# Filler matmuls in the drop box and the preparation, and an earlier second strip of queries and keys in the local attention

## The chip, the cores and the metric

The kernel runs on 1 core of one Trainium2 chip. The metric is the device time of one execution in microseconds (us). A difference of about 0.2% (18 us) is what a measurement of this kernel can tell from no change.

## What is computed

32 images of 64 channels and 56x56 pixels go through four layers in float32:

- L0: attention in windows of 7x7 tokens (4 heads of 16 channels) behind a layer norm, with a projection and a residual, then a second norm, a two-layer network with GELU and a residual.
- L1: every 2x2 patch is averaged; the low part goes through one 64x64 mix, the high part (the rest) through another, each with a batch norm and a PReLU; both are added.
- L2: the drop box. Per image the 38 channels with the largest gates are taken; in each of these a 5x5 box around the largest pixel is set to zero and the rest is scaled up.
- L3: global attention over the 3136 pixels, with queries and keys of 8 channels and values of 64.

```python
pooled = x.mean(axis=(2, 3))
M = sigmoid(w2 @ relu(w1 @ pooled));  T = top_k(M, 38)
out = where(T, x * (1 - in_box(argmax(x), 5)) * lam, x)          # L2
energy = q @ k;  attn = softmax(energy);  out = v @ attn.T + x   # L3
```

## The kernel before

Images are taken two at a time, one on partitions 0 to 63 and one on 64 to 127, so there are 16 pairs, one after the other, each with all four layers in SBUF. The order on each engine is written out by hand; semaphores with counted values join the engines, and each engine runs its instructions in order. PSUM has 8 banks; the program names a bank by its number in `ps[:, bank, ...]`.

**Local attention** (L0) goes through 8 strips of 7 image rows. For a strip, TensorE (PE) makes queries (`queries`, L666, into bank 6), keys (`keys`, L673, into bank 4, or 7 for strip 0), scores in two halves (`scores`, L685, banks 0 to 3), values (`values`, L720, into bank 6), transposes of the probabilities (L731, banks 4 and 5), the weighted sum (`attend`, L743, bank 7) and the projection (L752, bank 6). ScalarE (ACT) takes queries and keys out of PSUM (`queries_out`, L446; `keys_out`, L453), makes the exponentials (`exps`, L490) and takes values (`values_out0`, L484), probabilities (L494) and sums (L499) out. VectorE (DVE) makes, per half, the row maximum (L1063), the subtraction (L1072), the row sum (L1078) and its inverse (L1085). Strip 0's queries, keys and scores are made at the end of the pair before. Since queries and values share bank 6, the queries of strip s+1 wait until ACT has taken out the values of strip s:

```python
def queries(pair, s):
    pe.wait_ge(s_xn, pair * STRIPS + s + 1)
    if s >= 1:
        pe.wait_ge(s_v, pair * STRIPS + s)
```

Then come a norm, the network (L783, L789) and L1 (L794 to L804).

**The drop box** (L2): PE makes two small products (L808 behind the pooled sums L1170; L812), while DVE runs a chain of small steps that finds the largest pixel, the box and the scale (L1189 to L1226). GpSimd (POOL) writes the box (`box`, L384) and DVE applies it to a chunk of 448 pixels (`drop`, L1232).

**The preparation** of L3 goes by 7 chunks of 448 pixels. Per chunk PE makes queries and keys (`queries_and_keys`, L821), values by key (`values_by_key`, L831) and, behind a split of the numbers into three bf16 parts on ACT, DVE and POOL, a stack of the parts (`stack`, L841, banks 2 to 5, rows 0 to 95), which ACT takes out (L551). With that go the first score chunks: `score_chunk` (L860) makes four matmuls that write the four groups of 32 rows of bank 6 or 7, and DVE takes the maximum (`largest`, L1239). There are 56 such chunks before the second pass: 6 in group 0, 8 in each of groups 1 to 6, and 2 at the end. In groups 1 to 6 the preparation steps stand between the chunks. Then DVE splits the maxima (L1278 to L1283), PE spreads them (`shift_rows`, L872), and the **second pass** begins: scores (L882), exponentials on ACT (L602), numerators (L893), pair sums on POOL (L415) and denominators (L904), with the rest of the score chunks (L860) between them. It takes some 315 us of a pair's 556 and is not touched.

Of the kernel before, what the change touches and what calls it, by code (L numbers as in the profile page):

```python
# [29 lines left out]
ACT = mybir.ActivationFunctionType  # L30
X_AXIS = mybir.AxisListType.X

IMAGES, C, H, W = 32, 64, 56, 56
# [3 lines left out]
HD = C // HEADS  # L37
T = WS * WS
STRIPS = H // WS
WIN = W // WS  # L40
DUO = WIN // 2
DUOS = STRIPS // 2
SC = WS * W
UNITS = 2 * STRIPS
TP = 64
# [10 lines left out]
KP = 32 * PARTS  # L56
# [25 lines left out]
def tile_rows(t):  # L82
    return MT if t < TILES - 1 else LAST
# [85 lines left out]
def half_strip(pair, strip, half):  # L169

    return pair * UNITS + strip * 2 + half
# [35 lines left out]
def program(nc, a, out, pairs=PAIRS):  # L207

    es = ExitStack()
    with es:  # L210
        def sb(name, shape, dt=F32):
            return es.enter_context(nc.sbuf_tensor(name, shape, dt))
# [8 lines left out]
        sel32, sel = sb("sel32", [KP, 2, 2, KP]), sb("sel", [KP, 2, 2, KP], BF16)  # L221
# [17 lines left out]
        xc, lv = sb("xc", [128, N]), sb("lv", [128, N])  # L239
        sq = sb("sq", [128, 2, SC])  # L240
        q, k = sb("q", [128, WIN, TP]), sb("k", [128, 2, WIN, T])
        vh = sb("vh", [128, 2, WIN, HEADS, 2, HD])
# [17 lines left out]
        p = sb("p", [128, RING, 2, BQ])  # L260
# [4 lines left out]
        ps = es.enter_context(nc.psum_tensor("ps", [128, 8, 512], F32))  # L265
# [7 lines left out]
        s_xn, s_qmm, s_kmm, s_vmm, s_q, s_k, s_v = map(sem, ("xn", "q_mm", "k_mm", "v_mm", "q_out", "k_out", "v_out"))  # L273
# [150 lines left out]
        def _(act):  # L424
# [37 lines left out]
            for pr in range(pairs):  # L462
# [16 lines left out]
                def values_out0(s):  # L479

                    act.wait_ge(s_vmm, pr * STRIPS + s + 1)
                    for i in range(2):
                        r = slice(TP * i, TP * i + T)
                        last = nc.scalar.activation(vh[r, s % 2, :, :, i, :], ps[r, 6, :].rearrange("p (w h d) -> p w h d", w=WIN, d=HD), ACT.Copy)  # L484
                    last.then_inc(s_v, 1)

                def exps(s, g):
                    act.wait_ge(s_sub, half_strip(pr, s, g) + 1)
                    probs = ex[:, s % 2, g, :, :, 0:T]
                    nc.scalar.activation(probs, probs, ACT.Exp, scale=float(HD) ** -0.5).then_inc(s_ex, 1)  # L490

                def probs_out(s, g):
                    act.wait_ge(s_t, half_strip(pr, s, g) + 1)
                    nc.scalar.activation(pt[:, g, :, :].rearrange("p h (w t) -> p h w t", t=T),  # L494
                                         ps[:, 4:6, :].rearrange("p h (w t) -> p h w t", t=TP)[:, :, :, 0:T], ACT.Copy).then_inc(s_pt, 1)

                def attended_out(s):
                    act.wait_ge(s_av0, pr * STRIPS + s + 1)
                    nc.scalar.activation(o[:, :], ps[:, 7, 0:SC], ACT.Copy).then_inc(s_o, 1)  # L499

                for s in range(STRIPS + 1):
                    if s < STRIPS:
                        exps(s, 0)
                    if s >= 1:
                        probs_out(s - 1, 0)
                    if s < STRIPS:
                        exps(s, 1)
                        values_out0(s)
                    if s >= 1:
                        probs_out(s - 1, 1)  # L510
                    if s + 1 < STRIPS:
                        queries_out(pr, s + 1)
                        keys_out(pr, s + 1)
                    if s >= 1:
                        attended_out(s - 1)
# [96 lines left out]
                for b in range(BLOCKS):  # L612
                    for t in range(TILES):
# [5 lines left out]
                        s = norm_step(b, t - 1)  # L619
# [9 lines left out]
        def _(pe):  # L629
            mm = nc.tensor.matmul  # L630
# [28 lines left out]

            def queries(pair, s):  # L660
                pe.wait_ge(s_xn, pair * STRIPS + s + 1)
                if s >= 1:
                    pe.wait_ge(s_v, pair * STRIPS + s)
                else:
                    pe.wait_ge(s_sq, pair * 2 * STRIPS + STRIPS)
                mm(ps[:, 6, 0:SC], flat(wq), xc[:, s * SC:s * SC + SC], start=True, stop=True).then_inc(s_qmm, 1)  # L666

            def keys(pair, s):
                if s >= 2:
                    pe.wait_ge(s_pt, half_strip(pair, s - 2, 1) + 1)  # L670
                elif s == 0:
                    pe.wait_ge(s_ln, pair * 2 * STRIPS + STRIPS)
                mm(ps[:, 4 if s else 7, 0:SC], flat(wk), xc[:, s * SC:s * SC + SC], start=True, stop=True).then_inc(s_kmm, 1)  # L673
# [23 lines left out]
            for pr in range(pairs):  # L697
# [16 lines left out]
                def values(s):  # L714

                    if s >= 2:
                        pe.wait_ge(s_res, pr * STRIPS + s - 1)
                    for w in range(WIN):
                        for i in range(2):
                            last = mm(ps[TP * i:TP * i + T, 6, w * C:w * C + C], xc[:, s * SC + w * T:s * SC + w * T + T],  # L720
                                      wv[:, :, i, :], start=True, stop=True)
                    last.then_inc(s_vmm, 1)

# [11 lines left out]
                def attend(s, g):  # L735

                    pe.wait_ge(s_pt, half_strip(pr, s, g) + 1)
                    if g == 0 and s >= 1:
                        pe.wait_ge(s_o, pr * STRIPS + s)
                    for w in range(WIN):  # L740
                        for h2 in range(HP):
                            h = 2 * g + h2
                            last = mm(ps[HB * h:HB * h + HB, 7, w * T:w * T + T], vh[:, s % 2, w, h, :, :].rearrange("p i d -> p (i d)"),  # L743
                                      pt[:, g, h2, w * T:w * T + T], start=True, stop=True)
                    if g == 1:
                        last.then_inc(s_av0, 1)

                def project(s):
# [2 lines left out]
                        pe.wait_ge(s_res, pr * STRIPS + s)  # L751
                    mm(ps[:, 6, 0:SC], wproj[:, :, :].rearrange("p i c -> p (i c)"), o[:, :], start=True, stop=True).then_inc(s_pr, 1)  # L752

                for s in range(STRIPS + 2):
                    if 1 <= s < STRIPS:
                        scores(pr, s, 0)
                    if s >= 2:
                        project(s - 2)
                    if 1 <= s < STRIPS:
                        scores(pr, s, 1)  # L760
                    if 1 <= s <= STRIPS:
                        transposes(s - 1, 0)
                    if s < STRIPS:
                        values(s)
                    if 1 <= s <= STRIPS:
                        transposes(s - 1, 1)
                        attend(s - 1, 0)
                    if s + 1 < STRIPS:
                        queries(pr, s + 1)
                        keys(pr, s + 1)  # L770
                    if 1 <= s <= STRIPS:
                        attend(s - 1, 1)
# [3 lines left out]
                for u in range(UNITS + 1):  # L776
                    n1 = pr * UNITS + u
                    if u < UNITS:
                        s = u // 2
# [4 lines left out]
                    if u >= 1:  # L784
                        s, i = (u - 1) // 2, (u - 1) % 2
# [18 lines left out]
                    mm(ps[:, b, 0:GC], wph[:, 0, :], xc[:, c0:e], start=False, stop=True, skip_group_check=True).then_inc(s_hmm, 1)  # L804

                pe.wait_ge(s_pool, pr + 1)
                mm(ps[0:64, 0, 0:1], w1[:, :], st[:, 0:1], start=True, stop=True).then_inc(s_hid, 1)  # L808
                pe.wait_ge(s_hida, pr + 1)
                for i in range(2):  # L810
                    r = slice(32 * i, 32 * i + 32)
                    mm(ps[C * i:C * i + C, 1, 0:C], hidden[r, 0:1].broadcast_to([32, C]), w2[r, :], start=True, stop=True).then_inc(s_zr, 1)  # L812

# [39 lines left out]
                def score_chunk(n):  # L855

                    g, e, i = CHUNKS[n]
                    free_bank("chunk", n)
                    for r in range(0, tile_rows(g), 32):
                        last = mm(ps[r:r + 32, chunk_bank("chunk", n), 0:EC], qst[0:KP, i, g * MT + r:g * MT + r + 32], kst[0:KP, i, e * EC:e * EC + EC],  # L860
                                  start=True, stop=True)
                    last.then_inc(s_e, 1)
# [85 lines left out]
                for c in range(ECN + AHEAD):  # L948
                    e = c - AHEAD

                    def prepare(j):
                        if j == 0 and c + 1 < ECN:
                            queries_and_keys(c + 1)
                        if j in (1, 2) and c < ECN:
                            values_by_key(c, j - 1)
                        if j == 3 and 1 <= c <= ECN:
                            stack(c - 1)

                    if e <= 0:
                        for j in range(4):  # L960
                            prepare(j)
                    if e >= 0:

                        pe.wait_ge(s_stk, (pr * ECN + e + 1) * 4)
                        for j in range(len(GROUPS0[e])):

                            score_chunk(sum(map(len, GROUPS0[:e])) + j)
                            if e >= 1:
                                prepare(j)
                for n in range(CH0 - len(GROUPS0[ECN]), CH0):  # L970
# [378 lines left out]
```

## Time and profile before

| | us |
|---|---|
| median of 3 runs | 8955.06 |
| lowest and highest run | 8954.16, 8970.46 |
| the profiled execution | 8959.69 |
| its span, first to last instruction | 8957.9 |
| mean granted TensorE clock over the span | 0.927 |

Busy shares of the span: PE 89%, its weight loads 46%, DVE 64%, ACT 54%, POOL 44%. Busy time is a mean over stages with different limits, so the rows below are taken from the two stages that the change touches. In a row of a timeline the first number is the start, the second the time from the start to the end of the merged instructions, and the bracket is the idle time of the engine before it, with what ended it.
### The profile page before, as it was taken

What the parts mean: (1) busy time and instruction counts of PE and PEld (TensorE: products, weight loads), DVE (VectorE), ACT (ScalarE), POOL (GpSimd) and SP (SyncE); (2) the same over time, 40 slices, a digit from 0 to 9 for tenths busy, and PEclk for the clock granted to TensorE, in tenths of its full rate; (3) what the DMA queues carried; (4) which work ended last, traced back from release to release, by engine and by line L of the source; (5) the groups of instructions that cost most, each with busy time, mean ns of one, the idle gap of its engine ahead of it and who ended that gap; (6) DMA issues with size and microseconds to landing.
All of it is one profiled execution on the core that took longest, in us unless ns stands there. A gap on an engine that the chain in (4) does not pass through costs nothing.

```text
span 8957.9 us, 241760 instructions
## 1 busy us (share of the span) xinstructions
PE 7989.9 (89%) x105962; PEld 4081.8 (46%) x105962; DVE 5768.0 (64%) x10040; ACT 4812.0 (54%) x9108; POOL 3931.4 (44%) x2309
## 2 busy tenths in 40 slices
PE   5898988979889898998979989799897998979989
PEld 3344444445444354453544535445354453544534
DVE  3665757667576675766757667575665756657566
ACT  3464554545545455564555646555465554655645
POOL 1352544526345263452634526254362543625436
PEclk9898998989989899998998989899898998989989
DMA  0000000000000000000000000000000000000000
GB/s 13 9 9 8 2 9 9 9 8 2 16 2 9 8 2 16 2 9 8 2 16 2 9 8 2 16 2 9 8 2 16 2 9 8 2 16 2 9 1 9
DMA packets 14556, 67.84 MB, mean 8 GB/s; under 512 B 8672, under 2 KB 9408, under 8 KB 9408
## 3 DMA queue, kind: packets, MB, share of 16 engines
q1 hardware_dynamic: 13504, 52.37, 1.6%
q8 instruction: 836, 13.70, 0.7%
q14 instruction: 216, 1.77, 0.1%
HBM read 26.67 MB, written 25.69 MB: 6 GB/s over the span
## 4 chain that ended last, share of the span: by engine, by line
PE 67%; DVE 15%; ACT 7%; issue 6%; POOL 5%; SPq 1%; POOLq 0%; DMA 0%; ACTq 0%; DVEq 0%
PE ps L893 20%; PE ps L860 12%; PE ps L882 10%; PE ps L904 5%; DVE nm L1239 4%; POOL psum L415 3%; DVE nmax L1063 3%; PE ps L789 2%; PE ps L783 2%; DVE ex L1072 2%; PE ps L821 2%; ACT vh L484 2%; PE ps L685 1%; PE ps L666 1%; PE ps L841 1%
## 5 line engine op out<-in xcount | busy, mean ns | idle before, releaser
L1239 DVE TENSOR_REDUCE nm<-ps 128x1 f32<-128x448 f32 x5600 | 3326.8, 621 | 1238.7 <-PE ps L860 1215.6
L415 POOL TENSOR_TENSOR psum<-p 128x896 f32<-128x896 f32 x1344 | 2825.0, 2102 | 2396.3 <-ACT p L602 2396.3
L602 ACT ACTIVATE p<-ps 128x448 f32<-128x448 f32 (+1 forms) x5600 | 2734.6, 541 | 1888.3 <-PE ps L882 1830.5
L893 PE MATMUL ps<-p,vt 128*32 128x448 f32 x22400 | 2749.3, 543 | 7.6 <-ACT acc L609 6.0
L860 PE MATMUL ps<-kst,qst 96*32 96x448 bf16 x21952 | 2289.1, 379 | 108.5 <-DVE nm L1239 107.8
L882 PE MATMUL ps<-qst,kst 99*32 99x448 bf16 x21952 | 1718.8, 356 | 13.2 <-ACT qst L590 13.2
L860 PEld LDWEIGHTS ps<-kst,qst 96*32 96x32 bf16 x21952 | 699.6, 96 | 1244.0 <-DVE nm L1239 536.8
L882 PEld LDWEIGHTS ps<-qst,kst 99*32 99x32 bf16 x21952 | 717.5, 97 | 671.9 <-issue 197.2
L893 PEld LDWEIGHTS ps<-p,vt 128*32 128x32 f32 x22400 | 751.8, 111 | 465.8 <-ACT p L602 118.2
L904 PE MATMUL ps<-psum,ones 128*32 128x224 f32 x10752 | 824.0, 353 | 14.1 <-POOL psum L420 14.1
L378 POOL TENSOR_TENSOR ex<-ex,rden 128x784 f32<-128x784 f32 x256 | 383.3, 1519 | 913.8 <-DVE rden L1085 913.8
L904 PEld LDWEIGHTS ps<-psum,ones 128*32 128x32 f32 x10752 | 377.8, 110 | 447.1 <-issue 357.5
L395 POOL TENSOR_TENSOR za<-za,lowy 128x224 f32<-128x224 f32 x224 | 148.4, 682 | 944.5 <-ACT zr L536 944.5
L1063 DVE TENSOR_REDUCE nmax<-ps 128x16 f32<-128x784 f32 x256 | 248.0, 969 | 468.9 <-PE ps L685 468.9
L490 ACT ACTIVATE ex<-ex 128x784 f32<-128x784 f32 x256 | 223.7, 874 | 502.3 <-DVE ex L1072 502.3
L821 PE MATMUL ps<-y,wqk 128*96 128x448 f32 x224 | 159.3, 804 | 213.9 <-DVE y L1232 191.9
L1289 DVE RECIPROCAL inv<-ps 128x224 f32<-128x224 f32 x112 | 173.7, 1551 | 265.5 <-PE ps L904 265.5
L731 PE MATMUL ps<-c_ident,ex 128*128 128x128 f32 x2048 | 289.1, 287 | 60.1 <-ACT pt L494 59.8
L405 POOL TENSOR_TENSOR parts<-rest,parts 32x448 bf16<-32x448 f32 x112 | 115.5, 1031 | 464.8 <-ACT parts L563 464.8
L685 PE MATMUL ps<-k,q 32*64 32x98 f32 x8192 | 240.9, 264 | 77.7 <-issue 75.3
L523 ACT ACTIVATE hid<-ps,vec 128x392 f32<-128x392 f32 x256 | 148.6, 587 | 249.2 <-PE ps L783 249.0
L731 PEld LDWEIGHTS ps<-c_ident,ex 128*128 128x128 f32 x2048 | 233.3, 147 | 97.9 <-issue 83.8
(188 smaller groups left out, 8356.2 us busy)
## 6 DMA issues: line engine op xcount, KB each, us to landing
x<-in_x SPq DMA_DIRECT2D x16, 1568.0 KB, 6.5
out<-y SPq DMA_DIRECT2D x16, 1568.0 KB, 5.1
vec<-in_qkv_b SPq DMA_DIRECT2D x24, 0.1 KB, 1.5
sel<-in_sel SPq DMA_DIRECT2D x1, 144.0 KB, 2.4
spread<-in_spread SPq DMA_DIRECT2D x1, 128.0 KB, 2.4
wproj<-in_proj_w SPq DMA_DIRECT2D x8, 4.0 KB, 1.6
wfc<-in_fc_w SPq DMA_DIRECT2D x3, 32.0 KB, 2.1
wqk<-in_WqT SPq DMA_DIRECT2D x6, 2.0 KB, 1.9
```

The costliest lines, as they stand in the source:

```text
L378: nc.gpsimd.tensor_tensor(probs, probs, rden[:, g, :, :].unsqueeze(3).broadcast_to([128, HP, 2 * DUO, T]), ALU.mult).then_inc(s_pn, 1)
L415: nc.gpsimd.tensor_tensor(psum2[:, kk % RS, :, :], p[:, 2 * kk % RING, :, :], p[:, (2 * kk + 1) % RING, :, :], ALU.add).then_inc(s_p2s, 1)
L602: nc.scalar.activation(p[0:m, t % RING, i, :], ps[0:m, score_bank(b, t, i), 0:BQ], ACT.Exp).then_inc(s_p, 1)
L685: last = mm(ps[TP * (w % 2):TP * (w % 2) + TP, h, d * 2 * T:(d + 1) * 2 * T], q[r, w, :], k[r, :, w, :], start=True, stop=True)
L731: last = nc.tensor.transpose(ps[:, 4 + h2, d * 128:d * 128 + 128], ex[:, s % 2, g, h2, 2 * d:2 * d + 2, :].rearrange("p i t -> p (i t)"), ...
L821: mm(ps[0:KP, 0, 0:EC], wqk[:, :], y[:, c * EC:c * EC + EC], start=True, stop=True).then_inc(s_qk, 1)
L860: last = mm(ps[r:r + 32, chunk_bank("chunk", n), 0:EC], qst[0:KP, i, g * MT + r:g * MT + r + 32], kst[0:KP, i, e * EC:e * EC + EC], start= ...
L882: last = mm(ps[r:r + 32, score_bank(b, t, i), 0:BQ], kst[:, i, t * MT + r:t * MT + r + 32], qst[:, i, b * BQ:b * BQ + BQ], start=True, sto ...
L893: last = mm(ps[r:r + 32, 4, 0:BQ], vt[:, t, r:r + 32], p[:, t % RING, r // C, :], start=t == 0, stop=t == TILES - 1)
L904: last = mm(ps[32 * r:32 * r + 32, 5, 0:QD], ones32[:, :], psum2[:, k % RS, r // 2, r % 2 * QD:r % 2 * QD + QD], start=k == 0, stop=k == S ...
L1063: v.tensor_reduce(nmax[:, g, :, :], ps[:, 2 * g:2 * g + 2, 0:SC].rearrange("p b (x t) -> p b x t", t=T), X_AXIS, ALU.max, negate=True).the ...
L1239: v.tensor_reduce(nm2[0:m, g, i, e:e + 1], ps[0:m, chunk_bank("chunk", n), 0:EC], X_AXIS, ALU.max).then_inc(s_m, 1)
```

## The change

Two things are changed on PE, with what they need on ACT.

First, fillers: matmuls of the constant `sel` (bf16) with itself, whose results nobody reads. `keep_busy(14)` stands ahead of L808, `keep_busy(64)` behind L812; each of these writes 96 rows and 384 columns of bank 7. `keep_busy_between` stands behind each score chunk of groups 0 to 6 (54 per pair) and writes 384 columns of rows 96 to 127 of bank 2.

Second, the queries and keys of strip 1 are issued ahead of the loop over strips, before the values of strip 0, and ACT takes them out ahead of strip 0's first exponentials. For that the values of strip 0 go to bank 7, the queries of strip 1 lose their wait for the values, and `attend`, which writes bank 7, waits for the values to be out.

```diff
@@ ACT
-  last = nc.scalar.activation(vh[...], ps[r, 6, :]..., ACT.Copy)
+  last = nc.scalar.activation(vh[...], ps[r, 6 if s else 7, :]..., ACT.Copy)
...
+                queries_out(pr, 1)
+                keys_out(pr, 1)
                 for s in range(STRIPS + 1):
...
-                    if s + 1 < STRIPS:
+                    if 1 <= s < STRIPS - 1:
                         queries_out(pr, s + 1)
                         keys_out(pr, s + 1)
@@ PE
             def queries(pair, s):
-                if s >= 1:
+                if s >= 2:
                     pe.wait_ge(s_v, pair * STRIPS + s)
-                else:
+                elif s == 0:
...
-   last = mm(ps[TP * i:TP * i + T, 6, w * C:w * C + C], ...
+   last = mm(ps[TP * i:TP * i + T, 6 if s else 7, w * C:w * C + C], ...
...
                 def attend(s, g):
                     pe.wait_ge(s_pt, half_strip(pr, s, g) + 1)
+                    if g == 0:
+                        pe.wait_ge(s_v, pr * STRIPS + s + 1)
...
+                queries(pr, 1)
+                keys(pr, 1)
                 for s in range(STRIPS + 2):
...
-                    if s + 1 < STRIPS:
+                    if 1 <= s < STRIPS - 1:
                         queries(pr, s + 1)
                         keys(pr, s + 1)
...
+                def keep_busy(count):
+                    for _ in range(count):
+                        mm(ps[0:KP, 7, 0:4 * KP], sel[:, 0, 0, :], sel[...]..., start=True, stop=True)
+                def keep_busy_between():
+                    mm(ps[KP:128, 2, 0:4 * KP], sel[:, 0, 0, 0:32], sel[...]..., start=True, stop=True)
+                keep_busy(14)
                 pe.wait_ge(s_pool, pr + 1)
...
+                keep_busy(64)
...
                             score_chunk(sum(map(len, GROUPS0[:e])) + j)
+                            keep_busy_between()
```

At the start of a pair, PE before (L685 strip 0's scores, L720 its values, L666 and L673 queries and keys of strip 1, L685 its scores, L731 the transposes):

```order
L685 MATMUL ps<-k,q 64x98 x32
L720 MATMUL ps<-wv,xc 49x64 x16
L666 MATMUL ps<-xc,wq 128x392
L673 MATMUL ps<-xc,wk 128x392
L685 MATMUL ps<-k,q 64x98 x32
L731 MATMUL ps<-c_ident,ex 128x128 x8
```

The same place with the change, where the lines are numbered two higher:

```order
L687 MATMUL ps<-k,q 64x98 x32
L668 MATMUL ps<-xc,wq 128x392
L675 MATMUL ps<-xc,wk 128x392
L722 MATMUL ps<-wv,xc 49x64 x16
L687 MATMUL ps<-k,q 64x98 x32
L733 MATMUL ps<-c_ident,ex 128x128 x8
```

The two matmuls of queries and keys have moved ahead of the 16 of the values. On ACT at the same place, before (L446 and L453 take out queries and keys, L490 exponentials, L484 values):

```order
L446 ACTIVATE q<-ps,vec 128x8x49
L453 ACTIVATE k<-ps,kb,c_image 128x392 x2
L490 ACTIVATE ex<-ex 128x16x49 x2
L484 ACTIVATE vh<-ps 49x32x16 x2
L446 ACTIVATE q<-ps,vec 128x8x49
L453 ACTIVATE k<-ps,kb,c_image 128x392 x2
L490 ACTIVATE ex<-ex 128x16x49
```

And with the change:

```order
L446 ACTIVATE q<-ps,vec 128x8x49
L453 ACTIVATE k<-ps,kb,c_image 128x392 x2
L446 ACTIVATE q<-ps,vec 128x8x49
L453 ACTIVATE k<-ps,kb,c_image 128x392 x2
L490 ACTIVATE ex<-ex 128x16x49 x2
L484 ACTIVATE vh<-ps 49x32x16 x2
L490 ACTIVATE ex<-ex 128x16x49
```

The second L446 and L453 now stand ahead of strip 0's two exponentials and its values. The third place is PE in the drop box and group 0 with the change (L810 is L1's last matmul; L816 and L820 are the fillers; L824, L828, L838, L848, L858 and L877 are L808, L812, L821, L831, L841 and L860 of before):

```order
L810 MATMUL ps<-xc,wph 128x448
L816 MATMUL ps<-sel 96x384 x14
L824 MATMUL ps<-st,w 64x1
L828 MATMUL ps<-w,hidden 64x64 x2
L816 MATMUL ps<-sel 96x384 x64
L838 MATMUL ps<-y,wqk 96x448 x2
...
L858 MATMUL ps<-parts,sel 96x448 x4
L877 MATMUL ps<-kst,qst 32x448 x4
L820 MATMUL ps<-sel 32x384
L877 MATMUL ps<-kst,qst 32x448 x4
```

The 64 fillers stand ahead of the first L838 in PE's order, and one filler stands behind every chunk of four L877.

## Rows read from the trace of the kernel before

**Rows 1.** The page: the chain that ended last, shares by line.

```profile
PE ps L893 20%; PE ps L860 12%; PE ps L882 10%; PE ps L904 5%; DVE nm L1239 4%; POOL psum L415 3%; DVE nmax L1063 3%; PE ps L789 2%; PE ps L783 2%; DVE ex L1072 2%; PE ps L821 2%; ACT vh L484 2%; PE ps L685 1%; PE ps L666 1%; PE ps L841 1%
```

**Rows 2.** Waits of PE: total us, times, longest us.

```profile
PE ps L821 <- DVE y L1232: 191.9, 48, 11.5
PE ps L666 <- ACT vh L484: 115.5, 110, 5.4
...
PE ps L872 <- DVE nmp L1283: 33.0, 16, 2.1
```

**Rows 3.** Stretches L808 to L872 of all 16 pairs: length, busy us, PEclk, DMA.

```profile
2470.42:2540.52 70.10, 47.54 (x323) 19.13 (x323) 52.22 (x112) 23.86 (x50) 14.54 (x14) 0.72 0.00 1
...
4665.46:4746.35 80.89, 59.29 (x322) 22.68 (x323) 52.53 (x112) 23.64 (x50) 14.50 (x14) 0.56 0.00 1
...
sum 1237.56, PE 885.00 PEld 344.28 DVE 840.63 ACT 379.54 POOL 231.65; mean PE 55.31 PEld 21.52 DVE 52.54 ACT 23.72 POOL 14.48
```

**Rows 4.** Stretches of the ninth pair: drop box, groups 2 to 4, second pass.

```profile
4666.60:4678.00 11.40, 0.00 (x0) 0.00 (x0) 9.56 (x33) 0.00 (x0) 2.31 (x3) 0.50 0.00 0
4700.00:4724.00 24.00, 22.33 (x112) 8.12 (x110) 12.77 (x23) 8.88 (x19) 3.07 (x3) 0.50 0.00 1
4748.20:4752.90 4.70, 4.70 (x44) 1.57 (x48) 1.25 (x2) 2.12 (x5) 2.08 (x1) 0.50 0.00 0
```

**Rows 5.** Timeline of PE, start of the ninth pair.

```profile
4506.65 0.93 PE L666 MATMUL ps<-xc,wq 128*128 128x392 f32 x2
...
4513.08 1.10 PE L720 MATMUL ps<-wv,xc 128*49 128x64 f32 x32
4519.60 1.65 PE L666 MATMUL ps<-xc,wq 128*128 128x392 f32 x2 [5.42 <-ACT vh L484]
```

**Rows 6.** Timelines of ACT and of DVE, the same place.

```profile
4515.62 0.87 ACT L490 ACTIVATE ex<-ex 128x784 f32<-128x784 f32 x1 [6.09 <-DVE ex L1072]
...
4518.28 1.17 ACT L484 ACTIVATE vh<-ps 49x512 f32<-49x512 f32 x2
...
4525.58 0.97 DVE L1063 TENSOR_REDUCE nmax<-ps 128x16 f32<-128x784 f32 x1 [5.83 <-PE ps L685]
```

**Rows 7.** Timeline of PE, drop box of the ninth pair.

```profile
4659.93 0.98 PE L804 MATMUL ps<-xc,wph 128*128 128x448 f32 x2
4665.46 0.37 PE L808 MATMUL ps<-st,w 128*64 128x1 f32 x2 [4.55 <-DVE st L1170]
4666.09 0.48 PE L812 MATMUL ps<-w,hidden 32*64 32x64 f32 x4 [0.25 <-ACT hidden L541]
4678.06 1.81 PE L821 MATMUL ps<-y,wqk 128*96 128x448 f32 x2 [11.49 <-DVE y L1232]
...
4684.90 0.99 PE L821 MATMUL ps<-y,wqk 128*96 128x448 f32 x2 [0.17 <-DVE y L1232]
```

**Rows 8.** Timeline of PE: bf16 matmuls of 96 rows at either clock.

```profile
4689.73 0.93 PE L841 MATMUL ps<-parts,sel 96*96 96x448 bf16 x4
4690.58 0.56 PE L860 MATMUL ps<-kst,qst 96*32 96x448 bf16 x8
...
4699.50 1.73 PE L841 MATMUL ps<-parts,sel 96*96 96x448 bf16 x4
4701.16 0.94 PE L860 MATMUL ps<-kst,qst 96*32 96x448 bf16 x8
```

**Rows 9.** Stretches: groups 1 to 3 at either clock, groups 4 on to L872, group 4 alone.

```profile
4694.14:4724.58 30.44, 28.48 (x138) 11.02 (x139) 17.01 (x30) 10.31 (x21) 3.07 (x3) 0.51 0.00 1
2499.13:2519.04 19.91, 17.21 (x138) 7.55 (x139) 16.64 (x30) 10.53 (x21) 3.07 (x3) 1.00 0.00 1
2519.04:2540.52 21.48, 16.72 (x115) 4.27 (x115) 16.56 (x33) 3.95 (x9) 0.00 (x0) 0.54 0.00 1
4170.02:4175.15 5.13, 3.91 (x40) 1.37 (x40) 4.53 (x9) 2.11 (x5) 0.00 (x0) 1.00 0.01 3
```

**Rows 10.** Timeline of DVE: six maxima in a row at the full clock.

```profile
2503.39 3.44 DVE L1239 TENSOR_REDUCE nm<-ps 128x1 f32<-128x448 f32 x6
```

More of the change, by code:

```diff
@@ L483, in values_out0 @@
                         r = slice(TP * i, TP * i + T)
-                        last = nc.scalar.activation(vh[r, s % 2, :, :, i, :], ps[r, 6, :].rearrange("p (w h d) -> p w h d", w=WIN, d=HD), ACT.Copy)
+                        last = nc.scalar.activation(vh[r, s % 2, :, :, i, :], ps[r, 6 if s else 7, :].rearrange("p (w h d) -> p w h d", w=WIN, d=HD), ACT.Copy)
                     last.then_inc(s_v, 1)
@@ L719, in values @@
                         for i in range(2):
-                            last = mm(ps[TP * i:TP * i + T, 6, w * C:w * C + C], xc[:, s * SC + w * T:s * SC + w * T + T],
+                            last = mm(ps[TP * i:TP * i + T, 6 if s else 7, w * C:w * C + C], xc[:, s * SC + w * T:s * SC + w * T + T],
                                       wv[:, :, i, :], start=True, stop=True)
@@ L804, in _ @@
                     mm(ps[:, b, 0:GC], wph[:, 0, :], xc[:, c0:e], start=False, stop=True, skip_group_check=True).then_inc(s_hmm, 1)
+                def keep_busy(count):
+                    for _ in range(count):
+                        mm(ps[0:KP, 7, 0:4 * KP], sel[:, 0, 0, :], sel[:, :, :, :].rearrange("p i a c -> p (i a c)"), start=True, stop=True)
+                def keep_busy_between():
+                    mm(ps[KP:128, 2, 0:4 * KP], sel[:, 0, 0, 0:32], sel[:, :, :, :].rearrange("p i a c -> p (i a c)"), start=True, stop=True)
+                keep_busy(14)
                 pe.wait_ge(s_pool, pr + 1)
```

## The prediction

> **What bounds the kernel now.** I read the chain of waits first: most of it is PE's own work in the second pass (L893, L860, L882), and the two touched places stand in it with small shares, L821, L841, L666, ACT L484 [rows 1]. The second pass isn't touched, so it stays. Then the waits of PE: its longest idle times are at L821 for DVE's drop box, 11.5 us once a pair, and at L666 for ACT's values, up to 5.4 us [rows 2]. Then the stretches with the granted clock, and this is the view that matters for the fillers. From L808 to L872 the same work takes 70.10 us in one pair and 80.89 in another; PE's busy time goes from 47.5 to 59.3 us while DVE's stays at 52, and PEclk is 0.72 against 0.56 [rows 3]. So this stage is bound by PE wherever its clock is low, and PE spends much of it at 1.2 GHz. All 16 stretches add up to 1237.6 us. The clock falls while PE waits for the pooled sums and the drop box (0.00 busy in 11.4 us, 0.50), and in the slow pairs it stays at 0.50 over 24 us in which PE is busy for 22.33; behind work without a gap in the second pass (4.70 of 4.70 us) it is at 2.4 GHz again [rows 4].
>
> **Queries and keys of strip 1.** Before, PE makes strip 0's values at 4513.08, is idle 5.42 us, and starts the queries at 4519.60, since ACT takes the values out at 4518.28, behind the second exponentials [rows 5, 6]. DVE pays for it: 5.83 us idle ahead of strip 1's first maximum at 4525.58 [rows 6]. With the change the queries start at 4513.1. At 2.4 GHz (0.93 us each, the second overlapping [rows 5]) keys are done at 4514.8 and ACT has both out by some 4516.1. The cost is there: both now stand ahead of strip 0's exponentials, which ran from 4515.62 [rows 6] and slip 0.5 us; DVE needs them only at 4517.4, behind its own maxima and subtractions, so that is covered. Strip 1's scores are then done by 4517.1 and DVE, free at 4519.75 (4525.58 less 5.83), goes on at once: 5.8 us saved. Where the clock is low there (1.65 us each [rows 5]), the keys come out 1.3 us later, the exponentials end 1.4 us behind DVE's need, and 4.4 us are left. I take 5.5, so 16 x 5.5 = **88 us**. The new wait in `attend` costs nothing: the values are out 1.2 us behind 4518.28, and the weighted sum, which stands behind the transposes, needs probabilities that come later still. No DMA moves. What is late next is DVE itself in strip 1, then the old 10 us rhythm.
>
> **The 14 and the 64 fillers.** No row has them. The nearest are four bf16 matmuls of 96 rows: from the start of L841 to that of the next work 0.85 us at the high clock and 1.66 at the low one [rows 8], 0.21 and 0.42 for 448 columns, which includes the change to other weights; scaled to 384 columns 0.18 and 0.36 is the upper bound, 384 columns over 2.4 and 1.2 GHz, 0.16 and 0.32, the lower. In a long row of one shape I take 0.165 and 0.33. The 14 last 2.3 us and lie in the 4.55 us ahead of L808 [rows 7]: cover enough, cost nothing. But 2.2 us of idle stay, so I expect the clock to fall still, around L808. The 64 start at some 4666.4 and the drop box is ready for L821 at 4678.06, so 11.6 us are free [rows 7]. At the high clock they take 10.5, at the low one 21.1. I take 4.7 us at the low clock, as long as the dense start of the second pass has it [rows 4]: 14 low fillers and 50 high ones, 13.0 us, **1.4 us late** per pair. In return the first L821 take 0.99 in place of 1.81 [rows 7], and the chain L821, split, drop, L821 up to 4684.90 shortens twice by some 0.85: **-1.7**.
>
> That the clock rises behind the fillers is the step I am least sure of. For it: they are work without a gap, as in the 4.70 us. Against it: in the 24 us PE was busy for 22.33 and nothing rose [rows 4], and much of what rises stands behind in the trace is float32 work over 128 rows, while a filler has 96. The Trainium skill ("TensorE: Matmul & The Clock Gate", What's actually happening) says that the low clock is the resting state and that sustained activity releases it, however many matmuls that is. By that page the sum is the 8720 below, by the 24 us read strictly it is the 8875 of the first rival; the row doesn't agree with the page in that simple form.
>
> **The 54 fillers between.** Each writes one group of 32 rows behind a chunk of four, 0.165 us high. Where DVE sets the pace, one maximum per 0.57 us (3.44 for six [rows 10]), they fit into PE's waits. In groups 1 to 3 PE runs without waits from chunk 0 to chunk 3, and there some three a group show: +0.5 us each group, **+1.5**. What they are to keep is the high clock: groups 1 to 3 take 19.91 us at 1.00 and 30.44 at 0.51 [rows 9]. In groups 4 to 6 and up to L872 even the quick pairs fall to 0.54 and take 21.48 us [rows 9]. At the high clock group 4 took 5.13 [rows 9]; with fillers I say 5.3, the same for group 5, ten maxima for the rest at 0.57, 5.7, and the 2.1 us of DVE's steps to L872 [rows 2]: 18.4, **-3.1**.
>
> **The sum.** L808 to L872 becomes, from a quick pair: 70.1 + 1.4 - 1.7 + 1.5 - 3.1 = 68.2 us for all 16: 1091 against 1237.6, **-146**. Behind L872 the second pass starts with 4.7 us at 0.50 [rows 4]; the idle time ahead of it stays, so I give back only 0.4 us a pair, -7. Together -88 - 146 - 7 = -241 on the profiled execution's 8959.7: 8719. That execution lies 4.6 us above the median of the runs shown, which doesn't count here: **8720 us**.
>
> **The rivals.**
>
> 1. *The 64 fillers never rise.* Then they last 21.1 us, the first L821 comes 9.5 us late and the 1.7 are not won; behind it the float32 work lifts the clock as before, and the fillers between keep it. A quick pair: 70.1 + 9.5 + 1.5 - 3.1 = 78.0, times 16 is 1248, +10. With -88 and -7: 8875. For it: 22.33 of 24 busy without a rise [rows 4]. With pairs of both kinds it lies between.
> 2. *The other side: the preparation stays at 1.2 GHz with the fillers in it.* Then they are PE work in a stage that PE bounds: 54 x 0.33 = 17.8 us, less some 5 that fall into waits (1.7 idle in 24 us [rows 4], over 68), so +12.8, and the 9.5 of before: 80.9 + 22.3 = 103.2, times 16 is 1651, +413, less 88: 9285. It decides from the point where the fillers cost a pair over 5.5 us more than the clock gives back. Against it: with fillers in the gaps PE is busy throughout, and the quick pairs hold 1.00 through groups 1 to 3 without any [rows 9].
> 3. *The early queries only move the wait.* If the exponentials, now behind the two take-outs on ACT, held up DVE by the whole 5 us, the 88 would go and 8808 be left. Against it: DVE has four steps of its own from 4513.6 to 4517.4.
> 4. *It doesn't do what it says:* the clock doesn't fall at all with the 14, the fillers end in time, and each pair gains 2 to 3 us more: 8680 and under.
>
> **How the numbers follow.** The forecast, 8680 to 8760, has a chance of 0.54; the first and third rival and mixtures, 8760 to 8890, 0.27; the fourth 0.06; the second and weaker forms of it 0.08, slower; what is left, 0.05, is no change. A measurement can tell about 0.2%, 18 us, from none. So faster 0.87, same 0.05, slower 0.08. The unknown prices move the forecast by this: fillers at 0.16 or 0.18, 64 x 0.02 = 1.3 us and up to 0.8 between, 16 x 2.1 = 34 up; 4.4 or 5.8 for the strips, 18 up or 5 down; clock low in the fillers for none or all. The range of 8 in 10 is 8685 to 8890; it takes in the first rival.
>
> **What would show it.** L838's wait for the drop box near nothing and its first row near 0.95 us; PEclk near 1.00 from there to L872, and 16 stretches of 68 us; DVE's wait at strip 1's first maximum gone. The 64 fillers at 0.33 to the end, with L838 9 us late, would be the first rival; groups 1 to 3 over 30 us the second; over 4 us of wait at strip 1 the third.

## The result, and the profile after

The changed kernel takes 8731.8 us in the median (8731.3 to 8732.2, four runs), the kernel before, run beside it, 8962.8 us (8954.2 to 8977.2, four runs): a ratio of 0.9741, 95% interval 0.9724 to 0.9758. It is faster by 2.6%. The profiled executions are 8731.3 and 8959.7 us, their spans 8729.4 and 8957.9; the mean granted clock of TensorE went from 0.927 to 0.98. What follows compares these two executions, stage by stage.

The touched lines have moved: L666 is L668 now, L673 L675, L720 L722, L808 L824, L821 L838, L841 L858, L860 L877, L872 L889, L1063 L1081; the MLP's two matmuls are L789 and L795 (L783 and L789 before). The fillers are L816 (14 and 64) and L820 (between chunks).

**Queries and keys of strip 1.** The timeline of PE in the changed kernel, start of the ninth pair (start us, us, then the instruction, and in brackets the idle time before it):

```profile
4421.14 0.93 PE L668 MATMUL ps<-xc,wq 128*128 128x392 f32 x2
4421.90 0.82 PE L675 MATMUL ps<-xc,wk 128*128 128x392 f32 x2
4422.65 1.10 PE L722 MATMUL ps<-wv,xc 128*49 128x64 f32 x32
```

The timeline of DVE there:

```profile
4421.67 0.97 DVE L1081 TENSOR_REDUCE nmax<-ps 128x16 f32<-128x784 f32 x1
...
4427.56 0.25 DVE L1103 RECIPROCAL rden<-den 128x16 f32<-128x16 f32 x1
4427.73 0.91 DVE L1081 TENSOR_REDUCE nmax<-ps 128x16 f32<-128x784 f32 x1
```

The queries stand ahead of the values, and DVE goes from its last reciprocal straight to strip 1's first maximum: no bracket, where 5.83 us stood before [rows 6]. From strip 0's first maximum to strip 1's it is 6.13 us in the mean of the pairs, 11.97 before.

**The drop box and the preparation.** The timeline of PE, ninth pair, drop box:

```profile
4565.02 2.44 PE L816 MATMUL ps<-sel 96*96 96x384 bf16 x14
4569.73 0.28 PE L824 MATMUL ps<-st,w 128*64 128x1 f32 x2 [2.28 <-DVE st L1188]
...
4570.52 12.28 PE L816 MATMUL ps<-sel 96*96 96x384 bf16 x64
4582.64 0.92 PE L838 MATMUL ps<-y,wqk 128*96 128x448 f32 x2
```

The 64 take 12.28 us, and L838 follows without a wait and at the high clock (0.92; 1.81 in [rows 7]). The stretches from L824 to L889, two of the sixteen and their sum (length, busy us of each engine, PEclk, DMA):

```profile
255.58:322.74 67.16, 59.23 (x440) 27.47 (x441) 52.13 (x112) 23.63 (x50) 13.86 (x14) 0.97 0.00 1
793.92:862.29 68.37, 60.45 (x440) 28.16 (x441) 52.13 (x112) 23.63 (x50) 13.87 (x14) 0.95 0.00 1
...
sum 1086.96, PE 960.02 PEld 446.88 DVE 834.06 ACT 378.13 POOL 221.81; mean PE 60.00 PEld 27.93 DVE 52.13 ACT 23.63 POOL 13.86
```

Six pairs take 67.16 us and ten 68.3 to 68.5; the 70 and the 81 us of [rows 3] are gone, 1237.6 us became 1087.0. Other stretches of the ninth pair: the MLP, the groups from the first chunk of scores on to L889, one group with its fillers, and the first 6.8 us behind L889:

```profile
4519.48:4550.00 30.52, 28.51 (x64) 8.30 (x64) 14.51 (x29) 13.06 (x19) 0.00 (x0) 0.89 0.00 1
...
4593.61:4636.89 43.28, 38.42 (x331) 13.45 (x331) 36.51 (x69) 16.54 (x35) 5.00 (x5) 1.00 0.01 1
4636.89:4643.73 6.84, 6.01 (x56) 2.44 (x60) 1.25 (x2) 3.52 (x8) 2.08 (x1) 0.51 0.01 2
...
4604.89:4612.15 7.26, 6.91 (x56) 2.75 (x55) 5.79 (x11) 3.44 (x7) 1.03 (x1) 1.00 0.01 1
```

The high clock lasts through all groups. Behind L889 it is low, as it was [rows 4]. And it is low in the MLP, which the change doesn't touch. The two waits of PE that [rows 2] led with have shrunk: L838 for DVE's drop box from 191.9 us to 21.9, L668 for ACT's values from 115.5 to 29.3 (total us, times, longest):

```profile
...
PE ps L824 <- DVE st L1188: 36.5, 16, 2.3
...
PE ps L889 <- DVE nmp L1301: 33.1, 16, 2.1
PE ps L795 <- ACT hid L525: 31.6, 16, 2.0
PE ps L789 <- DVE xc L1136: 30.6, 16, 1.9
...
PE ps L668 <- ACT vh L484: 29.3, 80, 0.4
PE ps L838 <- DVE rest L1265: 21.9, 16, 1.4
PE ps L838 <- DVE y L1250: 21.9, 32, 1.1
```

**Where the 228.5 us between the spans come from**, worked out from the starts of the stages' first instructions, summed over the pairs: strip 0's to strip 1's maximum -93.5; L824 to L889 -150.5; L889 to the next pair -5.4; MLP **+23.8**; all other stages together -2.9.

### The profile page after: what moved, and what is told of

Its sections match the earlier page's. It is cut to its first block, busy times and chain, and to the rows that moved or that the text cites. A ratio compares the mean times of both kernels' runs of the same rounds, so it can differ in the third digit from the quotient of the medians.

```text
span 8729.4 us, 246000 instructions
## 1 busy us (share of the span) xinstructions
PE 8092.3 (93%) x108074; PEld 4210.7 (48%) x108074; DVE 5759.2 (66%) x10040; ACT 4810.9 (55%) x9108; POOL 3921.8 (45%) x2309
## 4 chain that ended last, share of the span: by engine, by line
PE 71%; DVE 12%; ACT 7%; issue 5%; POOL 5%; SPq 1%; POOLq 0%; DMA 0%; ACTq 0%; DVEq 0%
PE ps L910 21%; PE ps L877 11%; PE ps L899 10%; PE ps L921 5%; DVE nm L1257 4%; POOL psum L415 3%; PE ps L795 3%; PE ps L816 2%; PE ps L789 2%; DVE nmax L1081 2%; DVE ex L1090 2%; PE ps L747 1%; PE ps L649 1%; PE ps L929 1%; ACT vh L484 1%
## 5 line engine op out<-in xcount | busy, mean ns | idle before, releaser
L877 PE MATMUL ps<-kst,qst 96*32 96x448 bf16 x21952 | 2194.8, 356 | 52.7 <-DVE nm L1257 33.6
L899 PE MATMUL ps<-qst,kst 99*32 99x448 bf16 x21952 | 1720.1, 356 | 13.2 <-ACT qst L592 13.2
L877 PEld LDWEIGHTS ps<-kst,qst 96*32 96x32 bf16 x21952 | 705.7, 95 | 1126.9 <-DVE nm L1257 483.8
L1081 DVE TENSOR_REDUCE nmax<-ps 128x16 f32<-128x784 f32 x256 | 246.9, 965 | 375.3 <-PE ps L687 375.3
L490 ACT ACTIVATE ex<-ex 128x784 f32<-128x784 f32 x256 | 223.5, 874 | 373.5 <-DVE ex L1090 373.5
L820 PE MATMUL ps<-sel 96*32 96x384 bf16 x864 | 281.7, 326 | 0.0
```

Source lines behind the costliest of these rows:

```text
L820: mm(ps[KP:128, 2, 0:4 * KP], sel[:, 0, 0, 0:32], sel[:, :, :, :].rearrange("p i a c -> p (i a c)"), start=True, stop=True)
L899: last = mm(ps[r:r + 32, score_bank(b, t, i), 0:BQ], kst[:, i, t * MT + r:t * MT + r + 32], qst[:, i, b * BQ:b * BQ + BQ], start=True, sto ...
L1081: v.tensor_reduce(nmax[:, g, :, :], ps[:, 2 * g:2 * g + 2, 0:SC].rearrange("p b (x t) -> p b x t", t=T), X_AXIS, ALU.max, negate=True).the ...
```

## The experiments

In the table each figure is the mean length of a stage in us per pair in the profiled execution, and in brackets how many of these us the granted clock was at its low level (1.2 GHz), both worked out from the trace. "Box" is L824 to L838, "first" from there to the first chunk of scores L877, "groups" on to L889, "second" on to the next pair's first maximum (in the last pair, to the end).

| kernel | strip 0 to 1 | strip 1 to 2 | MLP | box | first | groups | second |
|---|---|---|---|---|---|---|---|
| before | 11.97 (9.0) | 10.09 (2.6) | 28.68 (0.6) | 12.60 (12.6) | 12.64 (6.9) | 52.11 (40.6) | 323.55 (8.2) |
| changed | 6.13 (0.2) | 10.01 (3.4) | 30.16 (4.7) | 13.68 (5.4) | 10.98 (0.0) | 43.27 (0.3) | 323.21 (7.2) |
| strips_only | 6.61 (1.4) | 10.08 (2.3) | 29.59 (3.6) | 12.59 (12.6) | 12.79 (7.0) | 48.96 (31.1) | 323.80 (8.9) |
| fillers_only | 11.95 (8.1) | 10.34 (3.9) | 29.25 (1.9) | 13.64 (5.2) | 10.98 (0.0) | 43.27 (0.3) | 323.28 (7.2) |
| no_between | 6.25 (0.5) | 10.11 (3.4) | 29.83 (4.1) | 13.46 (4.8) | 10.98 (0.0) | 47.06 (25.6) | 323.34 (7.6) |
| no_box | 6.14 (0.2) | 10.07 (3.6) | 30.20 (6.4) | 12.59 (12.6) | 12.52 (6.6) | 43.27 (1.4) | 322.71 (6.1) |
| mlp_fill | 6.07 (0.0) | 10.05 (3.4) | 28.38 (0.0) | 13.63 (4.9) | 10.98 (0.0) | 43.27 (0.6) | 323.12 (6.9) |
| second_fill | 6.07 (0.1) | 11.01 (6.1) | 28.73 (1.3) | 12.91 (3.4) | 10.98 (0.0) | 43.25 (0.0) | 321.17 (0.7) |
| box_cover | 6.87 (2.2) | 10.38 (3.6) | 29.12 (2.6) | 12.59 (0.0) | 11.08 (0.2) | 43.29 (0.1) | 323.94 (8.9) |
| all_covered | 6.16 (0.3) | 10.39 (4.5) | 28.38 (0.0) | 12.60 (0.0) | 12.13 (4.3) | 43.23 (0.0) | 321.21 (0.9) |
| covered_longer | 7.06 (2.8) | 10.22 (3.0) | 28.38 (0.0) | 12.60 (0.0) | 11.08 (0.2) | 43.25 (0.0) | 321.67 (2.5) |
| second_no_box | 7.33 (3.6) | 10.99 (5.4) | 28.63 (1.1) | 12.60 (12.6) | 12.55 (6.6) | 43.23 (0.0) | 321.82 (3.1) |

### The two halves apart

strips_only is the changed kernel without any filler, fillers_only the kernel before with all of them.

```diff
-                keep_busy(14)
...
-                keep_busy(64)
...
-                            keep_busy_between()
```

> The change without any filler. Theory: the early queries and keys are worth 5.8 us a pair by themselves (11.97 us from strip 0's first maximum to strip 1's become 6.1), and the stage from L808 to L872 goes back to 70 to 81 us a pair. So about 8960 - 93 = 8867 us, between 8845 and 8900. Rival: the two parts need each other (the early queries pay only where the clock is high), then the strips give less than 60 us and the time is over 8900.

> The kernel before with all the fillers and the old order of strips. Theory: the stage L808 to L872 is 67 to 69 us in all 16 pairs, as in the changed kernel, worth 150 us; the first strips are 11.97 us again: 8731 + 93 = 8825 us, between 8800 and 8840, the upper part if the clock also falls in the two-layer network in every pair (24 us), the lower if that loss belongs to the shorter first strip. Rival: without the early queries the stage does not gain as much, over 8850.

strips_only took 8874.5 us (8856.3 to 8890.3), ratio 0.9925, interval 0.9900 to 0.9950; fillers_only 8793.9 (8786.9 to 8819.4), 0.9826, 0.9794 to 0.9857, on a kernel before of 8948.4. The first lies in its range, the second a little under the 8800 to 8840 of its theory. The rows of the table are from the fastest of strips_only's five runs and the slowest of fillers_only's four. In the stages each half does its own part: strip 0 to 1 falls by 5.4 us with the early queries and not at all with the fillers; "first" and "groups" fall by 10.5 us with the fillers. But strips_only's execution also gains 3.2 us a pair in the groups, which it doesn't touch: nine of its pairs have the quick groups (44.7 to 44.9 us), five in the kernel before. The kernel before spread from 8914.4 to 8971.9 us in its runs beside it, so the 3.2 us are not shown to come from the edit. Both lose about half a microsecond to one in the MLP. The ratios lie 0.75% and 1.74% under one, together about the 2.6% of the whole.

### Which fillers carry the gain

no_between is the changed kernel without the 54, no_box without the 14 and the 64.

```diff
-                            keep_busy_between()
```

```diff
-                keep_busy(14)
...
-                keep_busy(64)
```

> The changed kernel without the 54 fillers between the score chunks, with the 14 and the 64. Theory: the 64 lift the clock as now, but group 0 (one chunk per 0.57 us and nothing else) lets it fall as in the kernel before, in most pairs ahead of groups 1 to 3: stage about 78 us, 16 x 10 = 160 us slower than the changed kernel, about 8890; 8780 where the pairs are mixed. Rival: once lifted by the 64 the clock stays high through group 3 by itself, and the fillers between only cost their 0.6 us a group: stage 66 to 70, time 8715 to 8760.

> The changed kernel without the 14 and the 64, with the 54 between. Theory: the clock rises behind the first L838 and L848 as in the kernel before, and the 54 keep it high to L872; L808 to the first L877 takes 25.2 us as before in place of 24.7, so only 8 to 15 us slower than the changed kernel: 8740 to 8750. Rival: the 64 carry the gain and without them the clock is low in groups 1 to 3: stage over 75 us, time over 8840.

no_between took 8789.8 us (8773.7 to 8808.4), ratio 0.9825, 0.9789 to 0.9860: the mixed case. The clock is high after the box, as the "first" column says, and then falls early in four pairs (56.6 us for the groups) and late in twelve (43.4 to 44.7). no_box took 8734.2 us (8731.6 to 8735.9), ratio 0.9762, 0.9731 to 0.9793, against an expected loss of 8 to 15 us: there is none to speak of. The timeline of PE in no_box shows why; L836 is L838 there:

```profile
4582.36 1.81 PE L836 MATMUL ps<-y,wqk 128*96 128x448 f32 x2 [11.49 <-DVE y L1248]
...
4587.11 1.92 PE L846 MATMUL ps<-wv,y 128*128 128x128 f32 x8
4589.19 0.99 PE L836 MATMUL ps<-y,wqk 128*96 128x448 f32 x2 [0.17 <-DVE y L1248]
```

The preparation's own float32 matmuls bring the clock up in the middle of the first chunks (1.81 and 1.92, then 0.99), and the 54 keep it. So in this kernel the 64 win 1.54 us a pair in "first" (12.52 to 10.98), are 1.09 us late for it (12.59 to 13.68), and the second pass is 0.5 longer with them: nothing is left. The 54 are the part that pays.

### What made the MLP longer

mlp_fill puts fillers into the two idle stretches at the MLP's start.

```diff
+                        if u == 0:
+                            keep_busy(11)
                         pe.wait_ge(s_xm, pr * STRIPS + s + 1)
...
+                        if u == 1:
+                            keep_busy(11)
                         pe.wait_ge(s_g, n1)
```

> The changed kernel (8731.8 us) with eleven more of the 384-column matmuls ahead of the wait for the first hidden layer's input, and eleven ahead of the wait for the first GELU, in every pair. Theory: the MLP takes 1.5 us a pair longer after the change because the low clock, at 1.2 GHz for 3.4 or 6.8 us, now begins at the idle stretches of 1.91 and 2.01 us at the MLP's start; filled (eleven of 0.163 us are 1.8 us) they keep the clock high, the MLP goes back from 30.2 to 28.7 us, and the time to 8708 (8700 to 8716). Rival: the MLP is longer for a reason other than the clock (its own chain of ScalarE and VectorE), then the granted clock is 1.0 there and the time stays at 8728 to 8736. Second rival: the fillers are late themselves, or the clock falls in spite of them, then 8735 to 8760.

It took 8698.7 us (8694.7 to 8702.9), ratio 0.9724, 0.9692 to 0.9756, a little better than the 8700 to 8716 of its theory. The kernel before had the same idle stretches; its timeline of PE at the MLP of the ninth pair:

```profile
4617.36 1.58 PE L783 MATMUL ps<-xc,wfc 128*128 128x392 f32 x4 [1.91 <-DVE xc L1118]
4620.97 0.87 PE L789 MATMUL ps<-hid,wfc 128*64 128x392 f32 x2 [2.02 <-ACT hid L523]
```

and the stretch of its whole MLP:

```profile
4617.36:4645.74 28.38, 26.35 (x65) 7.90 (x65) 14.51 (x29) 13.07 (x19) 0.00 (x0) 1.00 0.00 1
```

The changed kernel's timeline:

```profile
4519.48 1.60 PE L789 MATMUL ps<-xc,wfc 128*128 128x392 f32 x4 [1.91 <-DVE xc L1136]
4523.09 1.57 PE L795 MATMUL ps<-hid,wfc 128*64 128x392 f32 x2 [2.01 <-ACT hid L525]
```

The same waits to a hundredth, and behind the second the same two matmuls take 0.87 us in one and 1.57 in the other. mlp_fill's timeline (L783 is the filler, L800 and L808 the two matmuls):

```profile
4506.06 1.95 PE L783 MATMUL ps<-sel 96*96 96x384 bf16 x11
4508.14 1.58 PE L800 MATMUL ps<-xc,wfc 128*128 128x392 f32 x4
4509.56 1.95 PE L783 MATMUL ps<-sel 96*96 96x384 bf16 x11
4511.75 0.87 PE L808 MATMUL ps<-hid,wfc 128*64 128x392 f32 x2 [0.23 <-ACT hid L525]
```

With the idle time filled the MLP takes 28.38 us in every pair at the high clock, 28.5 us less over the pairs; it is also better than before, which had low clock there in a few pairs. The clock is the cause of the +23.8.

### Covering the other idle stretches

second_fill covers the two waits at the start of the second pass; box_cover makes the 14 into 26 and the 64 into 62; all_covered is mlp_fill, second_fill and box_cover together.

```diff
+                for _ in range(12):
+                    keep_busy_between()
                 shift_rows(0)
+                for _ in range(5):
+                    keep_busy_between()
```

```diff
-                keep_busy(14)
+                keep_busy(26)
...
-                keep_busy(64)
+                keep_busy(62)
```

> The changed kernel with twelve more of the 384-column matmuls ahead of the wait for the row maxima at the start of the second pass (idle 2.07 us) and five behind the shift rows (idle 0.83 us). Theory: the 6.8 us at 1.2 GHz behind the shift rows begins with that idle time, and the matmuls there bind the stretch, so half of 6.8 us is won in each pair: 54 us, 8678 (8670 to 8700). Rival: that stretch is bound by ScalarE's exponentials, which PE at 1.2 GHz feeds in time or nearly so: 8720 to 8735 although the clock is 1.0 there.

> The changed kernel with 26 fillers in place of 14 ahead of the drop box and 62 in place of 64 behind it. Theory: 26 of 0.163 us cover the whole 4.6 us wait, the clock doesn't fall there, the 62 then take 10.1 us and end before the first chunk is ready (11.5 us of wait in the kernel before), so that the 1.05 us a pair by which the fillers are late is won and the high clock of the first chunks kept: 17 us, 8715 (8708 to 8720). Rival: the clock falls in spite of the cover and the fillers are late again: 8728 to 8736.

> The three edits together. If each does what its theory says: 8732 minus 24, 54 and 17 us, 8637 (8620 to 8660); if the second pass is bound by ScalarE, 8685 to 8700; if none does anything, 8725 to 8740.

second_fill took 8679.7 us (8679.3 to 8680.1), ratio 0.9704, 0.9672 to 0.9736, the number of its theory, though not by its sum. PE at the start of the second pass there:

```profile
4609.97 2.11 PE L820 MATMUL ps<-sel 96*32 96x384 bf16 x12
4612.16 0.61 PE L889 MATMUL ps<-ident,nmp 128*3 128x128 bf16 x8
4612.60 0.98 PE L820 MATMUL ps<-sel 96*32 96x384 bf16 x5
4613.80 0.75 PE L899 MATMUL ps<-qst,kst 99*32 99x448 bf16 x12 [0.21 <-ACT qst L592]
```

L889 takes 0.61 (0.97 in the changed kernel), and "second" is 2.04 us shorter a pair: 33 us, not 54. The rest came from stages that the edit doesn't touch: the MLP gave 1.43 us a pair, the box 0.77, and strip 1 to 2 took 1.00 back.

box_cover took 8732.3 us (8730.2 to 8736.0), ratio 0.9764, 0.9732 to 0.9796: no gain, but not for the rival's reason. The clock doesn't fall in the box (0.0 in the table) and nothing is late, 1.09 us a pair won (the 62 now end 1.53 us early in every pair, and the clock falls behind that in one pair of 16); strip 0 to 1 and the second pass lose 0.74 and 0.73 us a pair, the MLP gains 1.04, and smaller losses make up the rest. all_covered took 8681.6 us (8677.9 to 8690.1), ratio 0.9709, 0.9676 to 0.9741, far from 8637: each cover works in its place, and in 11 of the 16 pairs the low clock now lies behind the box. Its timeline of PE, a pair in which it stays high and then one in which it falls:

```profile
4545.30 10.28 PE L783 MATMUL ps<-sel 96*96 96x384 bf16 x62
4557.10 0.99 PE L842 MATMUL ps<-y,wqk 128*96 128x448 f32 x2 [1.53 <-DVE y L1258]
...
5091.31 0.99 PE L842 MATMUL ps<-y,wqk 128*96 128x448 f32 x2 [1.52 <-DVE y L1258]
5093.68 1.78 PE L842 MATMUL ps<-y,wqk 128*96 128x448 f32 x2 [1.37 <-DVE rest L1273]
```

At the high clock throughout, 62 end 1.53 us too early here too. The last two runs go after that, and after no_box's "nothing". covered_longer has 70 in place of 62, second_no_box is second_fill without the 14 and the 64.

```diff
-                keep_busy(62)
+                keep_busy(70)
```

```diff
-                keep_busy(14)
...
-                keep_busy(64)
```

> The kernel with all three covers, with 70 fillers behind the drop box in place of 62. Theory: with 62 they ended 1.53 us before the first chunk's input in the ninth pair, the clock fell in the first chunks (L821 to L860 in the lines of before: 12.13 us a pair in place of 10.98 us, 4.27 us of low clock a pair); eight more of 0.163 us fill 1.3 us of it, the clock stays, and 18 us are won: 8663 (8655 to 8672). Rival: the 70 are late where the wait is shorter, up to 0.3 us a pair: 8664 to 8680. Second rival: the low clock turns up elsewhere in the pair: 8675 to 8690.

> The changed kernel with the 17 fillers at the start of the second pass, and without the 14 and the 64 around the drop box. If the box fillers gain nothing, as the two earlier runs with and without them say (8734 against 8732 us), then the same as with them: 8680 (8674 to 8690). If their gain was only hidden by what the second pass gave back (13.4 us against 5.3 us of gain there), it shows now that this pass is covered: the first chunks take 12.5 us a pair again in place of 11.0, 25 us, less the 5 us by which the 64 are late: 8700 (8692 to 8708).

covered_longer took 8690.9 us (8686.1 to 8695.3), ratio 0.9709, 0.9680 to 0.9739: no gain on all_covered's 8681.6, but 9 us more. "First" fell from 12.13 to 11.08, as said; strip 0 to 1 rose from 6.16 to 7.06, the second pass by 0.46 and strip 3 to the MLP, which the table leaves out, by 0.71: the second rival. In the ninth pair that stretch is

```profile
4406.81:4414.31 7.50, 5.75 (x108) 3.55 (x100) 6.02 (x9) 4.41 (x7) 0.95 (x1) 0.76 0.52 217
```

second_no_box took 8741.6 us (8735.9 to 8750.2), ratio 0.9769, 0.9739 to 0.9798, 62 us above second_fill and 10 above the changed kernel. Both expectations missed, the one with a cost at 8692 to 8708. Against second_fill, "first" costs the 1.57 us a pair that was expected, strip 0 to 1 another 1.26 and the second pass 0.65. So the box fillers do pay here, while they paid nothing in the changed kernel. The best of the versions is second_fill, with 8679.7 us against the changed kernel's 8731.8; all_covered (8681.6) can't be told from it.

## Why the prediction was right, and where it was not

The 8720 us forecast, against 8731.8, is the sum of terms that held and one stage that had no term.

1. *Strips, -88.* Measured -93.5. The 5.5 taken was a mean over both clocks; the clock was high in nearly all pairs and DVE won back the whole 5.83 [rows 6].
2. *The 64 late by 1.4 a pair.* Measured 1.09. The clock did fall ahead of L824, with 2.28 us of idle left, and rose within the 64: 12.28 us in six pairs and 13.2 to 13.4 in ten, 12.9 in the mean, where 13.0 was said (the six pairs are those in which L824 starts at 0.30 to 0.39 of the grid described below, the ten start at 0.03 to 0.13). The step called least sure held, and the first rival with it fell: 64 at the low clock would be 21.1 us.
3. *The first L821, -1.7.* Measured -1.66 (12.64 to 10.98).
4. *Fillers between, +0.5 a group in groups 1 to 3, and -3.1 from group 4 on.* A group took 7.26 us where 6.64 stood before (19.91 over three in [rows 9]), +0.6. From group 4 to L889 the ninth pair takes 17.95, where 18.4 was said: both are off by a little, the one up and the other down. The whole stage to L889 takes 43.27 in every pair. Stage L824 to L889: 67.9 in the mean, 68.2 predicted; -150.5 us, -146 predicted. The second rival needed over 30 us for groups 1 to 3; three groups of 7.26 take 21.8.
5. *The second pass, -7.* Measured -5.4, with 7.2 us of low clock a pair in place of 8.2. That the 0.4 us a pair come from the start of the pass, as said, no run isolates.
6. **The missed step** is "The second pass isn't touched, so it stays", read wider than it says: the sum carries a term only for stages that the change edits, and so takes the clock of every other stage as fixed. The MLP took 1.5 us a pair more, +23.8 us, through a lower clock behind the same idle time; mlp_fill shows that it is the clock.
7. *What the fillers are for.* The prediction gave the 64 the raising of the clock and the 54 the keeping of it. The keeping is right (no_between: the groups go back to 47.06). The raising the preparation can do by itself, behind 6.6 us of low clock in "first": no_box is as fast. The prediction's price list for the 64 (late 1.4, win 1.7) already said that they gain 0.3 us a pair by themselves; it was not drawn out that the quick pairs of [rows 3] get there without them.

That several terms were slightly too careful (5.5 and 4.5 us over all pairs) pays for under half of the missed 23.8; without that luck the forecast would have been 10 us further off.

The third rival fell with the missing bracket at L1081, the fourth because the clock still fell in the box; box_cover makes it not fall, and gains nothing, since the low clock turned up elsewhere.

Why the same idle time lowers the clock in one kernel and not in the other can be read from the traces. In each of the twelve, all changes of the granted clock lie on one even grid of moments that goes on through the whole execution, whatever stage is running. Call the place of the MLP's first matmul between two of these moments 0 at the one and 1 at the next. The nine kernels that have no fillers in the MLP give 144 pairs:

| place of the MLP's start | pairs | MLP, us |
|---|---|---|
| 0.19 to 0.47 | 60 | 28.37 to 28.38 |
| 0.48 to 0.58 | 40 | 29.92 to 29.98 |
| 0.57 to 0.83 | 39 | 30.14 to 30.53 |
| 0.95 to 0.97 | 5 | 28.37 to 28.38 |

In the kernel before 13 of the 16 pairs start at 0.19 to 0.31, in the changed kernel all 16 at 0.49 to 0.73: that is the +23.8. An edit far away moves the start of the MLP on the grid, and so second_fill, which leaves the MLP as it is, brings its low clock from 4.7 to 1.3 us a pair. The Trainium skill ("TensorE: Matmul & The Clock Gate", What's actually happening) says that the chip's look at the activity runs freely and is not reset when a kernel starts, so that the moment of a rise varies. The traces agree with it in that the grid goes on through all stages. No run shifted one stage alone by a chosen time, so this is read from pairs as they fell, not from an edit. The prediction didn't work out which places the edit would bring, so it could not tell whether the MLP would lose or not.

## What to carry to other kernels

Fillers pay where PE sets the pace for long and is idle in short pieces: one matmul behind each chunk cost 0.6 us a group and kept a clock worth 3.5 us a group (30.44 against 19.91 us for three in [rows 9]). A cover for one idle stretch is not worth what its own stage says: take the granted clock of every stage before and after, untouched ones too, and expect untouched stages to move either way (the MLP gave second_fill 1.43 us a pair, strip 0 to 1 took 0.74 from box_cover), so that covers don't add up. Fit the length of a block of fillers to the wait at the clock that it will have: 64 were 1.1 us late from a low start, 62 were 1.5 us early from a high one, which cost 1.15 us a pair in "first" in all_covered and 0.1 in box_cover.

## What the runs showed of the hardware

- The price of a filler: in second_fill 12 take 2.11 us and 5 take 0.98, so one of 384 columns at the high clock costs 0.161 us.
- Busy and raised are two things. PE was busy for 22.33 of 24 us and stayed at 0.50 [rows 4], while float32 matmuls raised the clock in no_box behind some 7 us with gaps of 1.37 and 0.17 us among them, and in the changed kernel it rose within the 64 fillers of 96 rows, which took 12.28 us.
- A wait of 2 us can be enough for the low level: it came behind 1.91 and 2.01 us at the MLP in the changed kernel, and behind 1.53 in 11 of 16 pairs of all_covered. The same 1.91 and 2.02 left the clock high in 13 of 16 pairs of the kernel before, and the same 1.53 in 15 of 16 of box_cover: where the wait lies on the grid decides as well as its length.
- Steady kernels vary less: the kernel before spread from 8905 to 8978 us over nine runs, the changed one stayed within 1 us over four, second_fill too.
